# Expert rows summed in two DRAM tables, by even and odd experts, and added to the residual rows in SBUF at the end

### What does this kernel compute?

```python
x = x + gnn(layernorm(x), src, dst, edge_attr_20, edge_weight, edge_attr_3, ...)
x = x + ffn(layernorm(x)[None], w_gating, w1, w2)[0]

# ffn: b, n, d, e, capacity = 1, 1250, 512, 16, 312
dispatch, combine, loss = top2_gating(x, w_gating)        # at most two experts for a row
expert_inputs  = einsum('bnd,bnec->ebcd', x, dispatch)
hidden         = relu(einsum('ebcd,edh->ebch', expert_inputs, w1))
expert_outputs = einsum('ebch,ehd->ebcd', hidden, w2)
output         = einsum('ebcd,bnec->bnd', expert_outputs, combine)
```

### What was edited?

There are two tables in place of `sum_tab`. Even experts add to `add_tab[0]`, odd ones to `add_tab[1]`, and the additions of expert e wait for those of expert e-2, of the same table. Both tables are filled with zeros during the sum over edges (SyncE starts this when 24 tiles of edges are summed), and `x` is no longer stored. After the last expert's products, SyncE reads table 0 back into SBUF and ScalarE reads table 1, each when its additions have landed, in five groups of two chunks. The target `back` takes the place of `region`, which holds the experts' activations, so both also wait for the last product (`s_eo`). VectorE adds both tables to `x` group by group, and SyncE stores each group to `out`.

```diff
+GROUPS = NC // 2
...
-        sum_tab = nc.dram_tensor("sum_tab", [N + CAP, D], F32).ap()
+        add_tab = [nc.dram_tensor(f"add_tab{b}", [N + CAP, D], F32).ap() for b in range(2)]
...
+        back = carve(region)(P, [2, NC, D])
...
+        def load_back(eng, b):
+
+            eng.wait_ge(s_added[b], 16 * SJ * (NE // 2))
+            eng.wait_ge(s_eo, SJ * NE)
+            for n in range(GROUPS):
+                for rows in (slice(0, SPLIT), slice(SPLIT, P)):
+                    eng.dma_start(back[rows, b, 2 * n:2 * n + 2, :],
+                                  add_tab[b][2 * P * n:2 * P * n + 2 * P, :].rearrange(
+                                      "(c p) d -> p c d", p=P)[rows]).then_inc(s_back[n], 16)
...
         @block.sync
...
-            sp.dma_start(sum_tab[N:N + CAP, :], x_in[0:CAP, :]).then_inc(s_sums, 16)
-            for c in range(NC):
-                sp.wait_ge(s_x1, c + 1)
+            sp.wait_ge(s_acc, HALF * PEEL)
+            for b in range(2):
+                sp.dma_start(add_tab[b][N:N + CAP, :], x_in[0:CAP, :]).then_inc(s_cleared, 16)
                 for rows in (slice(0, SPLIT), slice(SPLIT, P)):
-                    sp.dma_start(sum_tab[P * c + rows.start:P * c + rows.stop, :], x[rows, c, :]).then_inc(s_sums, 16)
+                    sp.dma_start(add_tab[b][0:N, :].rearrange("(c p) d -> p c d", p=P)[rows],
+                                 zero[rows].unsqueeze(1).broadcast_to([rows.stop - rows.start, NC, D])).then_inc(s_cleared, 16)
...
-            for b in range(2):
-                sp.wait_ge(s_added[b], 16 * SJ * (NE // 2))
-            sp.dma_start(out.rearrange("(p r) d -> p (r d)", p=125).rearrange("p (a k) -> (p a) k", a=2),
-                         sum_tab[0:N, :].rearrange("(p r) d -> p (r d)", p=125).rearrange("p (a k) -> (p a) k", a=2)
-                         ).then_inc(s_outst, 16)
-            sp.wait_ge(s_outst, 16)
+            load_back(sp, 0)
+            for n in range(GROUPS):
+                sp.wait_ge(s_total, n + 1)
+                for rows in (slice(0, SPLIT), slice(SPLIT, P)):
+                    sp.dma_start(out[2 * P * n:2 * P * n + 2 * P, :].rearrange("(c p) d -> p c d", p=P)[rows],
+                                 x[rows, 2 * n:2 * n + 2, :]).then_inc(s_outst, 16)
+            sp.wait_ge(s_outst, 32 * GROUPS)
...
         @block.gpsimd
...
             def add_rows(e, b):
 
-                if e > 0:
-                    pool.wait_ge(s_added[1 - b], 16 * SJ * ((e - 1) // 2 + 1))
+                wait_if(pool, s_added[b], 16 * SJ * (e // 2))
                 for j in range(SJ):
...
                     nc.gpsimd.indirect_dma_start(
-                        sum_tab, bass.IndirectOffsetOnAxis(ap=sidx[:, SJ * e + j:SJ * e + j + 1], axis=0),
+                        add_tab[b], bass.IndirectOffsetOnAxis(ap=sidx[:, SJ * e + j:SJ * e + j + 1], axis=0),
                         yo[:, b, j, :], None, compute_op=ALU.add).then_inc(s_added[b], 16)
...
-            pool.wait_ge(s_sums, 16 * (2 * NC + 1))
+            pool.wait_ge(s_cleared, 96)
...
         @block.scalar
...
             for e in range(NE):
                 expert(e, e % 2)
+            load_back(act, 1)
...
         @block.vector
...
+            for n in range(GROUPS):
+                to = x[:, 2 * n:2 * n + 2, :]
+                dve.wait_ge(s_back[n], 64)
+                v.tensor_tensor(to, to, back[:, 0, 2 * n:2 * n + 2, :], ALU.add).then_inc(s_first, 1)
+                dve.wait_ge(s_first, n + 1)
+                v.tensor_tensor(to, to, back[:, 1, 2 * n:2 * n + 2, :], ALU.add).then_inc(s_total, 1)
```

More of the change, by code:

```diff
@@ L343, in build @@
         s_added = [sem(f"s_added{b}") for b in range(2)]
-        s_sums = sem("s_sums")
+        s_cleared = sem("s_cleared")
+        s_back = [sem(f"s_back{g}") for g in range(GROUPS)]
+        s_first = sem("s_first")
+        s_total = sem("s_total")
         s_sidx = sem("s_sidx")
```

### What does the profiler show before the change?

How to read it: one execution, slowest core, us unless ns; L and a number is a source line. 1 busy time by engine, 2 the same in 40 slices (tenths; PEclk the granted TensorE clock), 3 DMA queues, 4 the chain that set the end, 5 groups by cost and what they waited for, 6 DMA issues and landing times.

```text
span 947.7 us, 15430 instructions
## 1 busy us (share of the span) xinstructions
PE 786.2 (83%) x3840; PEld 418.9 (44%) x3840; DVE 704.0 (74%) x2078; ACT 417.5 (44%) x1067; POOL 527.5 (56%) x538
## 2 busy tenths in 40 slices
PE   0485519999999999999999999999783399999992
PEld 0462214444444444444444444447582356655650
DVE  9999919999999999999999999995616312221210
ACT  0358715565555655556555665553350012222120
POOL 4620057777777777777777777710000247777762
PEclk9999959999999999999999999999955589999997
DMA  9129513334333433334333343421230148998876
GB/s 208 52 76 273 190 51 97 104 111 116 97 95 104 110 112 96 96 104 112 111 95 96 105 112 110 102 50 34 65 116 4 54 126 213 218 226 220 218 173 149
DMA packets 55625, 113.69 MB, mean 120 GB/s; under 512 B 11646, under 2 KB 24146, under 8 KB 55261
## 3 DMA queue, kind: packets, MB, share of 16 engines
q0 software_dynamic: 31472, 72.02, 30.7%
q1 hardware_dynamic: 23567, 41.09, 15.0%
q10 hardware_dynamic: 552, 0.17, 0.1%
HBM read 87.36 MB, written 23.82 MB: 117 GB/s over the span
## 4 chain that ended last, share of the span: by engine, by line
DVE 44%; PE 21%; issue 17%; DMA 6%; POOL 5%; DVEq 4%; ACT 1%; POOLq 0%
DVE work L971 6%; DVE work L983 5%; DVE shared L979 5%; DVE work L977 5%; DMA sum_tab<-shared,sidx 5%; DVE region L1004 5%; PE ps L1435 4%; PE ps L1420 3%; POOL sum_tab L607 3%; DVE shared L933 3%; DVE shared L974 2%; DVE shared L990 2%; PE ps L1289 2%; PE ps L1275 2%; DVE shared L931 2%
## 5 line engine op out<-in xcount | busy, mean ns | idle before, releaser
L558 POOL DMA_INDIRECT shared<-node_tab,work x185 | 177.0, 957 | 60.4 <-issue 55.2
L1289 PE MATMUL ps<-shared,onehot 128*64 128x256 f32 x1480 | 200.6, 391 | 12.0 <-ACT shared L729 9.1
L1275 PE MATMUL ps<-wf,work 128*128 128x512 f32 x370 | 204.7, 635 | 6.0 <-DVE work L957 5.5
L729 ACT ACTIVATE shared<-shared,work 128x128 f32<-128x128 f32 x555 | 176.7, 390 | 70.2 <-DVE shared L974 70.2
L548 POOL DMA_INDIRECT work<-edge_tab,idx x144 | 146.7, 1019 | 55.3 <-issue 30.5
L1289 PEld LDWEIGHTS ps<-shared,onehot 128*64 128x64 f32 x1480 | 93.8, 136 | 155.3 <-issue 126.8
L594 POOL DMA_INDIRECT shared<-y_tab,eidx x48 | 48.2, 1005 | 146.7 <-DVE eidx L1152 129.0
L1004 DVE TENSOR_TENSOR region<-region,ps 128x512 f32 x185 | 127.9, 692 | 0.4 <-DVE region L1004 0.4
L979 DVE TENSOR_TENSOR shared<-ps,shared 128x384 f32<-128x384 f32 x185 | 104.2, 564 | 0.0
L607 POOL DMA_INDIRECT sum_tab<-shared,sidx x48 | 77.4, 1613 | 41.8 <-DMA sum_tab<-shared,sidx 19.2
L548 POOL DMA_INDIRECT work<-edge_tab,idx_all x41 | 44.0, 1074 | 79.6 <-DVE idx_all L947 67.4
(11 more groups left out here) (232 smaller groups left out, 1210.4 us busy)
## 6 DMA issues: line engine op xcount, KB each, us to landing
we<-in_L_ffn_w_dram SPq DMA_DIRECT2D x32, 512.0 KB, 6.1
region<-zero SPq DMA_DIRECT2D x1, 5120.0 KB, 31.7
shared<-node_tab,work POOLq DMA_INDIRECT x185, 3.6
out_dram<-sum_tab SPq DMA_DIRECT2D x1, 2500.0 KB, 9.6
edge_tab<-shared SPq DMA_DIRECT2D x1, 2380.0 KB
work<-edge_tab,idx POOLq DMA_INDIRECT x144, 2.4
x<-in_x_dram SPq DMA_DIRECT2D x1, 2240.0 KB
node_tab<-tab_sb SPq DMA_DIRECT2D x10, 224.0 KB
```

The costliest lines, as they stand in the source:

```text
L558: nc.gpsimd.indirect_dma_start(xg[:, slot, :, :].rearrange("p a c -> p (a c)"), None, node_tab, bass.IndirectOffsetOnAxis(ap=rec_u[:, m4, ...
L729: ins = nc.scalar.activation(msg[:, t, 5 + i, :], msg[:, t, 8, :], ACT.Copy, scale=rec[:, m4, t, R_U + i:R_U + i + 1])
L1275: mm(ps[:, t % 2, :], h[:, b, 128 * t:128 * t + 128], wf2[:].rearrange("p g c -> p (g c)"), start=True, stop=False)
L1289: ins = mm(ps[COLS * half:COLS * half + COLS, 2 + t, 256 * part:256 * part + 256], lanes, msg[:, t, 4 * half + 2 * part:4 * half + 2 * par ...
```

### What were the times without the change?

| | |
|---|---|
| median of 3 runs | 950.92 us |
| profiled execution | 949.47 us |
| its span in the profile | 947.7 us |
| PE, DVE, POOL, ACT busy | 786.2, 704.0, 527.5, 417.5 us |
| DMA traffic | 113.69 MB, mean 120 GB/s |
| expert stage | about 748 to 937.7 us of the span |
| final copy to `out` | 937.7 us to the end |

### What was expected?

TensorE was taken to pace the expert stage and DMA traffic the end. Terms +14 +1 +1 -1.5 -1 = +13.5 us, less about 3 us for better overlap, gave 961 us, range 954 to 969.

### Did it help?

The kernel now needs 1.7% more time.

The changed kernel takes 967.84 us (median of 4 runs, 966.67 to 969.23) against 951.08 us before: a ratio of 1.0167, 95% interval 1.0134 to 1.0199. It is 16.8 us slower. The two profiled executions differ a little more, in their spans: 967.0 against 947.7 us, 19.3 us.

The account below looks back on a forecast made before the run.

Parts of the forecast that it names:

- The end: After the last addition: reading table 1 and storing, 5.1 MB at 230 GB/s, makes the tail 24 us instead of 10, +14.
- reads and stores that overlap better: At the kernel's end: about 3 us off the sum if reads and stores overlap better than estimated.
- Overlap at the seam: Around the last additions: reading table 0 from about 926 us delays them or is unfinished when they land, about +1 us.
- The clearing: During the sum over edges: clearing both tables moves another 5 MB beside the gathers, 0 to 2 us, +1 us taken.
- The freed additions: Expert stage: TensorE sets the pace, so freeing GpSimd's additions takes about 1.5 us off the path, no more.
- The rival: Expert stage: GpSimd's 19.2 us of waits were all on the path, giving about 943 us; faster by over 0.2% got 0.05.
- The stores of x: Stretch before the expert stage: without these stores ScalarE waits less for its own stores, -1 us allowed.

### Why was the prediction right in its total, and which of its terms were mis-sized?

The kernel was expected to become slower, from 951 to 961 us, with a range of 954 to 969; it takes 967.84 us. The main cause was named: the end of the kernel needs more DMA traffic than one copy from DRAM to DRAM. From TensorE's last matmul to the end the kernel took 18.7 us before and takes 33.5 us now, 14.8 of the 19.3 us between the two traces. Most of the rest is the clearing of the tables, 4 to 5 us. The single terms did less well: two costs that the forecast took at 1 us each came to about 5 us each. That the time still fell inside the range, 1.2 us from its upper bound, was luck in part, as nothing in the range stood for these two.

**The end.** Forecast: 5.1 MB of reading and storing at 230 GB/s and 2 us more, 24 us where the copy took 10. From this 3 us were taken off for reads and stores that overlap better. Measured: from the last landed addition to the end 22.4 us (944.6 to 967.0), at a DMA share of 1.02 to 1.05 for its first 12 us. With table 0 not read back at all, so that just these 5.1 MB were left, it took 20.0 us, 10.0 more than the copy, against 11 forecast; with one table and half of the additions it took 18.9 us. The mechanism and its size held, though the trace offers a second reading: VectorE makes its ten additions without a gap for 12 us. A run in which the five additions of table 0 were made ahead of all others, so that the others waited for their data each time, took 967.30 us against 967.94; the additions aren't what sets the end. With 2.56 MB less to read and the same ten additions the kernel took 962.44 us, 5.5 us less. The size of the end is confirmed by two variants that both clear in an idle stretch and both free the additions, one with the new end (962.62 us) and one with the old copy (948.51 us): 14 to 15 us apart, with one table more to clear in that stretch and the stores of x left out in the first.

That ScalarE and SyncE both issue the reads brings no second path. The Trainium skill, "DMA: Bandwidth & Descriptors", section "Issuing engines are not separate DMA queues", says that DMAs of all issuing engines run on the same 16 DMA engines and only save issue time; this trace agrees, with a share of 1.02 while table 0's rest and table 1 are in flight together.

**Overlap at the seam.** This step failed. Forecast: 1 us for the reading of table 0 beside the last additions. Measured: 2.4 us more from the last matmul to the last landed addition (8.7 before, 11.15 after), and a rest of table 0 that holds up table 1, so that its first group is there 6.6 us after the request. Without the reading of table 0 this took 4.4 us, and the last additions landed in 5.4 us in place of 9.2. So the term is 4.8 us against the kernel before: 2.4 us up to the last landed addition, and 2.4 us of the 22.4 behind it, which were 20.0 without this reading. Against the same kernel without the reading it is 6.0 us (3.8 and 2.2). One reason is a row that was misread. The forecast took the last expert's outputs as scaled at 927.3 us and let the reading start at about 926, but that row is ScalarE's second tile; the third is scaled on VectorE at 929.10, and the reading must wait for TensorE's last product, at 929.0. At the forecast's own 230 GB/s 2.56 MB take 11.1 us (an estimate). From 926 us they would be read when the last addition lands at 937.7 us, from 929.0 us they are not. In the trace 0.44 MB were left at that moment.

**The clearing.** This step failed. Forecast: 1 us for 5 MB, because the DMA engines have room beside the gathers (share 0.37 of the time). The two tables with their rows for padding are in fact 6.4 MB. Measured: the mean share was no guide, since the clearing takes all that is free at once. For 26 us the share is 0.97 and the landing time of the gathers grows from 3.6 to 9.1 us. VectorE, which was busy without a gap there, then waits and loses 4.4 us. With the same clearing moved to a stretch in which the DMA engines are idle (share 0.00) the kernel takes 962.62 us, 5.3 us less (4.0 us by the ratios to the kernel before on each chip). The Trainium skill, "DMA: Bandwidth & Descriptors", section "Queues, rings and completion order", says that each DMA engine takes turns between the queues that have work; a bulk transfer on SyncE's queue then slows the gathers of GpSimd's queue without stopping them, and the 9.1 us agree with that.

**The freed additions.** Forecast: 1.5 us and no more, since GpSimd's 19.2 us of waits for landed additions lay beside a TensorE that was never idle for long. Measured: the expert stage is 1.1 us shorter, and the kernel before with only the additions freed (a second table, cleared in an idle stretch) took 948.51 us against 949.55 (ratio 0.9984, 0.9962 to 1.0006). The rival, that all 19.2 us were on the path and the kernel would reach 943 us, is ruled out. Here is where the expected gain of the change went: it was off the critical path.

One measurement doesn't fit a simple picture of this. The changed kernel with its additions chained again took 976.67 us, 9 to 10 us more, with an expert stage of 191.4 us against 182 in the kernel before with the same chain on one table. The chain's period and TensorE's are close: the additions started every 10.6 us on average before ((928.06 - 769.10) / 15), TensorE needs 10.42 us for an expert (1.07 + 4.20 + 5.15), and in the chained variant the period was 11.24 us. Of the 10.5 us by which its stage is longer than that of the changed kernel, 7.4 are three waits of TensorE for late tokens (1.3 us before). Most of the rest is a lower granted clock after two of them (2.9 and 2.4 us long), means of 0.65 and 0.59 over the next 4 us; after the third, 2.1 us long, it stayed at 1.00. So a stop of the bottleneck can cost more than its own length. Why the chain is longer there stays open; a variant with one table, chained, had 186.4 us in its trace, which tells neither for nor against the second table.

**The stores of x.** Forecast: 1 us from the stretch that normalizes the rows, as its own stores compete with them. Measured: nothing. From the start of the last addition to x to the token indices it is 61.4 us before (685.7 to 747.0) and 61.5 after (691.1 to 752.6).

In sum, forecast and then measured: the end +14 and -3 for overlap, against +10.0; the seam +1 against +4.8; the clearing +1 against +5.5; the freed additions -1.5 against -1.1; the stores of x -1 against 0. That is 10.5 us against 19.2 in the traces. The 5.5 us are the later start of the expert stage between two single executions, and about 1 us of it was there before the clearing began. Over all traces the sum over edges takes 494.0 to 495.2 us with the clearing beside it and 488.7 to 489.4 without, so the clearing costs about 5 us. The medians differ by 16.8 us, not 19.3.

### What carries over to other kernels?

A wait on an engine that isn't the bottleneck is worth what the bottleneck waits because of it: 19.2 us of waits on GpSimd stood for 1.1 us of the stage, and the row that told it was TensorE's wait for late tokens, 1.3 us. Ask of every byte that a change moves in which stretch it moves: the same 6.4 MB of clearing cost 4 to 5 us beside gathers that VectorE was about to need and nothing that could be measured in a stretch without DMA traffic, while the mean share promised room in both. Where all data must pass through the DMA engines behind the last result, count passes: one copy of 2.56 MB became two reads and one store, and adding in SBUF, fast as it is, buys nothing for that.

### What did the runs show of the hardware?

Stores from SBUF to DRAM moved more per second than reads, at a DMA share of 1.0 in each. With stores of zeros beside gathers it was 391 GB/s in all from 228 to 238 us of the changed kernel. With table 0 added ahead of table 1, a stretch that is nearly all stores (958 to 963 us) had 370 GB/s. Where only tables are read back into SBUF it was 247 GB/s (944.6 to 951 us of the changed kernel).

```profile
228.00:238.00 10.00, 8.36 (x44) 3.83 (x42) 8.42 (x27) 3.88 (x12) 7.10 (x9) 1.00 1.01 391
```

The Trainium skill, "DMA: Bandwidth & Descriptors", section "Specifications", puts the limit of a core's share of HBM at about 358 GB/s. The 391 GB/s stand above it; the measurement decides for this case, where one core alone is at work.

VectorE adds two f32 operands of 125x1024 in SBUF in 1.22 to 1.23 us. The Trainium skill, "VectorE: DVE Perf Modes", section "The TRN2 errata — SBUF-src ops pay a fixed extra latency per instruction", has (N+151)/0.96 ns for it; an estimate by that for N = 1024 is 1224 ns, and the trace agrees.
